# A four-layer transformer kernel with its feed-forward operands in one pass, weights dequantised on TensorE, and a new order

## What was changed

- Dequantising a unit of weights: the rounded values are left unscaled as bf16, and the transpose is a matmul by a diagonal matrix of the chunk's largest values, which GpSimd writes. The scaling by 1/448 for each operand moves into the activation behind the sum. ScalarE's multiplication back is gone.
- The result of that matmul is copied from PSUM straight into resident tiles w0 and w1 of the short float32 type. The store to DRAM, the reload and the split are gone. W0's units now come first.
- The feed-forward products take one pass, with operands of that type.
- The activations of the feed-forward layer are quantised and turned in the same way.
- Queries and keys are computed already transposed, head by head, in full float32, as are values; their splits, the transposes of queries and keys and the copies around them are gone. Scores and what follows go by groups of four heads.
- The mixing layer works on one batch of 64 rows at a time, with unpadded tables and all spectra of the context computed early.
- The router's two products are joined ahead of time into one matrix. The last update moves from GpSimd to VectorE.
- The lists of all engines are written anew.

The core of the diff:

```diff
-            def scales(dve, u):
...
-                dve.tensor_scalar(u_scale[:, r, :], u_abs[:, r, :], 0.0001, 1.0 / FP8_MAX, ALU.max, ALU.mult)\
-                dve.reciprocal(u_inv[:, r, :], u_scale[:, r, :]).then_inc(prep_scale, 1)
+            def scales(dve, first, units):
...
+                dve.tensor_tensor(u_largest[:, rows, :], u_abs[:, rows, :], few, ALU.max).then_inc(prep_scale, 1)
+                dve.reciprocal(u_inv[:, rows, :], u_largest[:, rows, :]).then_inc(prep_scale, 1)
+                dve.tensor_tensor(u_inv[:, rows, :], u_inv[:, rows, :], few, ALU.mult).then_inc(prep_scale, 1)
...
+            def diagonal(pool, u, half):
...
+                pool.tensor_tensor(u_diag[:, u % 2, part, :], ident16[:, :].unsqueeze(1).broadcast_to([P, KD, P]),
+                                   spread(u_largest[:, u, part]), ALU.mult).then_inc(prep_diag, 1)
...
             def added(dve, u):
-                dve.tensor_tensor(u_scaled[:, r, :, :], u_scaled[:, r, :, :], u_power[:, :, :], ALU.add)\
+                dve.tensor_tensor(u_q[:, u % 2, :, :], u_x[:, u % XRING, :, :], u_power[:, u % 2, :, :], ALU.add)\
...
             def rounded(dve, u):
-                dve.tensor_tensor(u_scaled[:, r, :, :], u_scaled[:, r, :, :], u_power[:, :, :], ALU.subtract)\
+                dve.tensor_tensor(u_q[:, u % 2, :, :], u_q[:, u % 2, :, :], u_power[:, u % 2, :, :], ALU.subtract)\
...
-            def dequantised(act, u):
-                for c in range(2 * KD):
-                    last = act.activation(u_scaled[:, r, c, :], u_scaled[:, r, c, :], ACT.Copy, scale=u_scale[:, r, c:c + 1])
...
             def turn(pe, u, half):
-                    last = pe.transpose(bank[7][:, k * P:(k + 1) * P], u_scaled[:, r, half * KD + k, :], ident)
+                    last = pe.matmul(bank[7][:, k * P:(k + 1) * P], u_q[:, u % 2, c, :], u_diag[:, u % 2, c, :],
+                                     start=True, stop=True)
...
             def turned(act, u, half):
-                act.copy(u_out[:, u % 2, half, :], bank[7][:, :]).then_inc(prep_T_sb, 1)
+                act.copy(w0[:, n, :] if n < KF else w1[:, n - KF, :], bank[7][:, :]).then_inc(prep_T_sb, 1)
...
             def queries(pe, t, g, heads):
-                attn_pe.product(pe, [bank[n][:, :] for n in range(3)],
-                                [lambda c, w=w: w[:, c, :, :] for w in (a_hi, a_lo)],
-                                [lambda c, n, w=w: w[:, c, n * 512:(n + 1) * 512] for w in (wqkv_hi, wqkv_lo)])\
+                for h in heads:
+                    at = (g * GROUP + h) * HD
+                    for c in range(KD):
+                        last = pe.matmul(bank[n % 2][0:HD, h * P:(h + 1) * P], wqkv[:, c, at:at + HD], a_nT[:, c, :],
+                                         start=(c == 0), stop=(c == KD - 1))
...
             def up(pe, t, g):
                 for c in range(KD):
-                    for i, j in THREE:
-                        last = pe.matmul(bank[g][:, 0:(b - a) * P].rearrange("p (u n) -> p u n", n=P),
-                                         (f_xhi, f_xlo)[i][:, c, :], (w0_hi, w0_lo)[j][:, a:b, c * P:(c + 1) * P],
+                    last = pe.matmul(bank[n % 2][:, 0:(b - a) * P].rearrange("p (u n) -> p u n", n=P),
+                                     f_xT[:, c, :], w0[:, a:b, c * P:(c + 1) * P], start=False, stop=(c == KD - 1))
...
             def down(pe, t, g):
                 for c in range(*GROUPS[g]):
-                    for i, j in THREE:
-                        last = pe.matmul(bank[7][:, :], (f_dhi, f_dlo)[i][:, c, :], (w1_hi, w1_lo)[j][:, c, :],
+                    last = pe.matmul(bank[7 - t][:, :], f_dT[:, c, :], w1[:, c, :], start=False, stop=(c == KF - 1))
```

More of the change, by code:

```diff
@@ L64, in padded, with twice @@
         return np.concatenate([m[:n - 1], m[n - 1:2 * n - 1].sum(0, keepdims=True)])
+    def twice(m):
+        return np.concatenate([m, m])
     tables = {
[L67 to L71, removed]
+        "of_context": twice(np.concatenate([spectrum(n, False), spectrum(n, True)], axis=1)),
+        "of_tokens": twice(np.concatenate([spectrum(n, False), spectrum(n, False)], axis=1)),
+        "lags": np.concatenate([back(n, False), back(n, True)]),
+        "values": twice(padded(wide)), "values_swapped": twice(padded(wide_swapped)),
+        "weights": twice(wide[:n]),
         "from128": back(2 * n, False)[:, :n], "from128_swapped": -back(2 * n, True)[:, :n],
@@ L114, in build @@
         ident = ident_sb[:, :]
+        ident16 = take("ident16", [P, P], BF16)
         gates = take("gates", [P, 4])
+        gain = take("gain", [P, 1])
         stats = take("stats", [P, T, 6])
@@ new lines, in build @@
+        f_xlargest = take("f_xlargest", [P, KD], BF16)
+        f_xinv = take("f_xinv", [P, KD])
+        f_abs = take("f_abs", [P, KF], BF16)
+        f_largest = take("f_largest", [P, KF], BF16)
+        f_inv = take("f_inv", [P, KF])
+        W0_AT = place["next"]
+        W1_AT = W0_AT + KF * D * 4
+        QKV_AT = W1_AT + KF * D * 4
+        WO_AT = QKV_AT + KD * QKV * 4
+        LOW_AT = WO_AT + WO_CHUNKS * D * 4
+        TABLES_AT = LOW_AT + 2 * KD * D * 4
+        REST_AT = TABLES_AT + (FF + D) * 2
@@ new lines, in build @@
+        w0 = carve(W0_AT, W1_AT)("w0", [P, KF, D], F32R)
+        w1 = carve(W1_AT, QKV_AT)("w1", [P, KF, D], F32R)
+        wqkv = carve(QKV_AT, WO_AT)("wqkv", [P, KD, QKV])
+        wo = carve(WO_AT, LOW_AT)("wo", [P, WO_CHUNKS, D])
+        take = carve(LOW_AT, TABLES_AT)
+        low_a = take("low_a", [P, KD, D])
+        low_b = take("low_b", [P, KD, D])
+        take = carve(LOW_AT, TABLES_AT)
+        a_p = take("a_p", [P, 2, GROUP, P])
+        a_pT = take("a_pT", [P, 2, GROUP * P])
+        a_o = take("a_o", [P, WO_CHUNKS, 2, SEQ])
@@ new lines, in build @@
+        u_power = take("u_power", [P, 2, CHUNKS, P], BF16)
+        u_q = take("u_q", [P, 2, CHUNKS, P], BF16)
+        u_diag = take("u_diag", [P, 2, CHUNKS, P], BF16)
+        take = carve(QKV_AT, WO_AT)
+        f_n = take("f_n", [P, KD, P], BF16)
+        f_x = take("f_x", [P, KD, P])
+        f_xpower = take("f_xpower", [P, KD, P], BF16)
+        f_xq = take("f_xq", [P, KD, P], BF16)
+        f_xdiag = take("f_xdiag", [P, KD, P], BF16)
+        f_xT = take("f_xT", [P, KD, P], F32R)
+        f_act = take("f_act", [P, KF, P], BF16)
@@ L336, in build @@
+        SCALED_BY = [n for n, (_, units) in enumerate(SCALE_CALLS) for _ in range(units)]
+        context_hat, context_hat_sb = sem("context_hat"), sem("context_hat_sb")
+        mix_q, mix_prod, mix_corr, mix_corr_sb, mix_top, mix_exp, mix_wT, mix_wT_sb, mix_w, mix_wprod, mix_back = (
+            sem(f"mix_{n}") for n in ("q", "prod", "corr", "corr_sb", "top", "exp", "wT", "wT_sb", "w", "wprod", "back"))
         MIXTOP = 21
+        HATS = [(0, 0), (1, 0), (0, 1), (0, 2), (1, 1), (1, 2)]
         def by_row(a):
@@ new lines, in turn, with of_weights, back @@
+                last.then_inc(mix_wT, 1)
+            def of_weights(pe, t):
+                pe.wait_ge(mix_wT_sb, t + 1)
+                for b in range(2):
+                    pe.matmul(home(t, b)[:, :], mat["weights"][rows_of(b), :], wT[rows_of(b), :],
+                              start=True, stop=True).then_inc(mix_w, 1)
+            def back(pe, t, part):
+                pe.wait_ge(mix_wprod, t * 4 + 2 * part + 2)
+                if part == 0:
+                    pe.wait_ge(context_hat_sb, 12)
+                for b in range(2):
+                    last = pe.matmul(bank[t][rows_of(b), :], mat[("from128", "from128_swapped")[part]],
+                                     wprod[:, b, part, :], start=(part == 0), stop=(part == 1))
+                if part:
+                    last.then_inc(mix_back, 1)
@@ new lines, in queries @@
+            def queries(pe, t, g, heads):
+                n = t * KV + g
+                if heads[0] == 0:
+                    pe.wait_ge(attn_nT_sb, t + 1)
+                    if n == 0:
+                        pe.wait_ge(q_loaded, 16)
+                    if n >= 2:
+                        pe.wait_ge(attn_q_sb, n - 1)
+                    elif t == 0:
+                        pe.wait_ge(updated["mix"], T)
+                for h in heads:
+                    at = (g * GROUP + h) * HD
+                    for c in range(KD):
+                        last = pe.matmul(bank[n % 2][0:HD, h * P:(h + 1) * P], wqkv[:, c, at:at + HD], a_nT[:, c, :],
+                                         start=(c == 0), stop=(c == KD - 1))
+                if heads[-1] == GROUP - 1:
+                    last.then_inc(attn_q, 1)
@@ new lines, in turn_p, with attend @@
+            def turn_p(pe, t, g):
+                n = t * KV + g
+                pe.wait_ge(attn_inv, 2 * n + 2)
+                for i in range(GROUP):
+                    last = pe.transpose(bank[2 + n % 2][:, i * P:(i + 1) * P], a_p[:, n % 2, i, :], ident)
+                last.then_inc(attn_pT, 1)
+            def attend(pe, t, g):
```

(78 more changed lines are left out.)

2106 lines of the change are left out of this document (903 added, 1203 removed).

## What the kernel has to compute

```python
# attention, 16 heads of 96, 4 key/value heads, batches of 64 queries and 128 keys
q = (latents @ Wq.T).reshape(b, q_len, H, HD)
k = (hidden @ Wk.T).reshape(b, s_len, KV, HD)      # hidden = context, latents
v = (hidden @ Wv.T).reshape(b, s_len, KV, HD)
scores = jnp.einsum('bkgqd,bksd->bkgqs', q, k) * scale
attn = jax.nn.softmax(scores.astype(jnp.float32), axis=-1)
out = jnp.einsum('bkgqs,bksd->bkgqd', attn, v)
return out.transpose(...) @ Wo.T

# feed-forward, 512 -> 1792 -> 512
def _quant_dequant_fp8(x):                          # rows, chunks of 128
    amax = jnp.max(jnp.abs(xr), axis=-1, keepdims=True)
    scale = jnp.maximum(amax, 0.0001) / FP8_MAX
    q = (xr / scale).astype(jnp.float8_e4m3fn)
    return q.astype(jnp.float32) * scale
W0d, W1d, Xd = (_quant_dequant_fp8(a) for a in (W0, W1, X))
D = jax.nn.gelu(Xd @ W0d.T + bias0, approximate=False)
Dd = _quant_dequant_fp8(D.astype(bfloat16))
E = (Dd @ W1d.T + bias1).astype(bfloat16)

x = x + tanh(g_xattn[0]) * _L0_xattn(_layernorm(x), ctx, ctx)
x = x + tanh(g_ffn[0])   * _L0_ffn(_layernorm(x), ...)
x = x + tanh(g_xattn[1]) * _L1_xattn(_layernorm(x), ctx, ...)
x = x + tanh(g_ffn[1])   * _L1_ffn(_layernorm(x), ...)
```

## Where the time went without the edit

| | |
|---|---|
| time, median of 3 runs | 261.05 us (258.07 to 261.63) |
| profiled execution, span of its slowest core | 256.1 us |
| spans of the 8 cores | 253.2 to 256.1 us |
| TensorE busy | 209.1 us (82%), 898 matmuls |
| VectorE busy | 201.0 us (78%) |
| ScalarE busy | 164.7 us (64%) |
| GpSimd busy | 46.3 us (18%) |
| moved by DMA | 31.35 MB |
| chain that ended last | VectorE 36%, TensorE 15%, issue 13%, ScalarE 13%, GpSimd 4% |

### One profiled run, no edit

One profiled execution on the slowest core, in us unless ns is written; L12 is line 12 of the kernel. 1 busy time (PEld: TensorE's weight loads), 2 busy tenths in 40 slices (PEclk: granted clock), 3 DMA queues, 4 the chain that ended last, 5 costly groups with the idle time before them and its releaser, 6 DMA issues.

```text
span 256.1 us, 3022 instructions; the slowest of 8 cores (253.2 to 256.1 us)
## 1 busy us (share of the span) xinstructions
PE 209.1 (82%) x898; PEld 139.4 (54%) x898; DVE 201.0 (78%) x382; ACT 164.7 (64%) x457; POOL 46.3 (18%) x44
## 2 busy tenths in 40 slices
PE   0269699899993999978879989994999981699991
PEld 0127273563562447968747756672666460468780
DVE  2578887899889499989999949989497999537730
ACT  2746568566964447999988999989647513233410
POOL 0101110104064100010000000010715351412243
PEclk9997869999998699999979999998699997599999
DMA  3999305980012024025893089251498000000001
GB/s 70 311 299 304 119 0 159 272 344 7 0 63 60 0 86 165 0 82 166 214 362 124 1 273 250 95 165 79 150 317 276 0 0 0 0 3 0 0 30 52
DMA packets 13858, 31.35 MB, mean 122 GB/s; under 512 B 1682, under 2 KB 1939, under 8 KB 13844
## 3 DMA queue, kind: packets, MB, share of 16 engines
q1 hardware_dynamic: 13844, 31.18, 38.5%
HBM read 23.31 MB, written 7.86 MB: 122 GB/s over the span
## 4 chain that ended last, share of the span: by engine, by line
DVE 36%; PE 15%; issue 13%; ACT 13%; POOL 4%; POOLq 1%; DVEq 0%; ACTq 0%
ACT u_scaled L299 4%; DVE u_scaled L286 3%; ACT u_scaled L267 3%; DVE u_scaled L292 3%; DVE prep_small L256 3%; DVE prep_small L253 3%; PE bank L1055 3%; PE bank L527 2%; DVE small L1168 2%; ACT a_p L872 2%; PE bank L796 2%; DVE wqkv_lo L1378 2%; DVE u_power L277 2%; PE bank L1031 2%; POOL w_lo L1226 2%
## 5 line engine op out<-in xcount | busy, mean ns | idle before, releaser
L267 ACT ACTIVATE u_scaled<-u_raw,prep_small 128x128 f32<-128x128 bf16 x112 | 35.4, 402 | 10.2 <-DVE prep_small L259 10.1
L299 ACT ACTIVATE u_scaled<-u_scaled,prep_small 128x128 f32<-128x128 f32 x112 | 34.3, 401 | 0.1
L224 POOL TENSOR_TENSOR rstd<-mv,eps_power 128x1 f32<-128x1 f32 x8 | 1.8, 225 | 132.3 <-DVE mv L212 132.3
L253 DVE TENSOR_REDUCE prep_small<-u_raw 128x8 f32<-128x1024 bf16 x14 | 17.0, 1214 | 9.6 <-DMA u_raw<-in_W 9.5
L796 PE MATMUL bank<-wo,a_o 128*128 128x512 f32 x48 | 22.2, 592 | 0.0
L312 PE MATMUL bank<-ident_sb,u_scaled 128*128 128x128 f32 x112 | 18.6, 292 | 4.2 <-ACT u_out L319 2.3
L319 ACT COPY u_out<-bank 128x512 f32<-128x512 f32 x28 | 16.6, 594 | 6.6 <-PE bank L312 6.5
L312 PEld LDWEIGHTS bank<-ident_sb,u_scaled 128*128 128x128 f32 x112 | 13.8, 149 | 12.7 <-issue 7.6
L292 DVE TENSOR_TENSOR u_scaled<-u_scaled,u_power 128x1024 f32<-128x1024 f32 x14 | 17.1, 1223 | 0.3
L286 DVE TENSOR_TENSOR u_scaled<-u_scaled,u_power 128x1024 f32<-128x1024 f32 x14 | 17.1, 1218 | 0.2
L1102 ACT ACTIVATE f_scaled<-f_act,small 128x128 f32<-128x128 bf16 x28 | 9.1, 392 | 12.4 <-DVE small L1171 12.4
(11 more groups left out here) (189 smaller groups left out, 549.5 us busy)
## 6 DMA issues: line engine op xcount, KB each, us to landing
dequantised<-u_out SPq DMA_DIRECT2D x14, 512.0 KB, 3.2
w<-dequantised SPq DMA_DIRECT2D x6, 1024.0 KB, 8.5
u_raw<-in_W SPq DMA_DIRECT2D x14, 256.0 KB, 4.6
wqkv<-in_Wqkv SPq DMA_DIRECT2D x1, 3072.0 KB, 15.9
wo<-in_Wo SPq DMA_DIRECT2D x1, 3072.0 KB, 15.2
wqkv<-in_Wqkv SPq DMA_DIRECT2D x1, 1536.0 KB, 11.0
low_a<-in_A SPq DMA_DIRECT2D x1, 1024.0 KB, 14.2
low_b<-in_B SPq DMA_DIRECT2D x1, 1024.0 KB, 16.3
```

The lines of the kernel that those rows point to most:

```text
L253: dve.tensor_reduce(u_abs[:, r, :], u_raw[:, r, :, :], AX.X, ALU.max, apply_absolute_value=True)\
L267: last = act.activation(u_scaled[:, r, c, :], u_raw[:, r, c, :], ACT.Copy, scale=u_inv[:, r, c:c + 1])
L299: last = act.activation(u_scaled[:, r, c, :], u_scaled[:, r, c, :], ACT.Copy, scale=u_scale[:, r, c:c + 1])
```

## Forecast, written ahead of the run

The prediction took VectorE's density to bound the first stretch and each tile's serial chain to limit the feed-forward saving. It summed 20 + 125 + 53 = 198 us of span, plus 5 us, to about 203 us, range 186 to 222 us.

## Timing with the edit

Change in run time: -24.1%.

The kernel after takes 197.85 us (median of 4 runs, 196.23 to 198.72) against 260.86 us for the one before. The ratio is 0.759, with a 95% interval from 0.753 to 0.766: 63 us less. The kernel before had medians from 258.4 to 260.9 us in these comparisons, so a difference in us between two comparisons carries about 2 us of doubt.

A forecast was written before the change was run, and what follows sets the result against it.

The forecast's parts named there:

- the long first stretch: From 20 to 180 us, weights prepared beside mixing, experts and attention: 160 to about 125 us at the same density of VectorE.
- VectorE 30 us lighter: First stretch: the split of Wqkv, the halved rounding, other splits, copies and tiny scale steps together take 30 us off VectorE.
- The second rounding step: VectorE's step in the first stretch, 17.1 us on float32, should halve to about 8.5 us with all operands in bf16.
- the copies of attention: First stretch: copies named among the work leaving VectorE, without a size of their own in the 30 us estimate.
- ScalarE's multiplication back, 34.3 us: First stretch: ScalarE loses its multiplication back of the weights, 34.3 us.
- The queries in full float32 are no saving: Transposed fp32 queries in attention: full float32 costs TensorE about what three short passes did.
- Two passes of three, 47.6 us: Feed-forward layer: two of three passes go, 2 x (12.9 + 10.9) = 47.6 us of TensorE.
- the tail from 76 to 53 us: Feed-forward stretch from 180 us on: 76 to 53 us, as each tile's steps stay in series and some weight units move in.
- 5 us from span to time: Whole kernel: times lie 5 us above the span, added to 198 us of span.
- Diagonals on GpSimd under 40 us: New on GpSimd: 28 + 10 diagonals at 963 ns each, under 40 us, beside the other engines.
- The slower case: Diagonals of 3 us limit every weight unit, stall VectorE and halve TensorE's clock: near 268 us; slower by over 2%, chance 0.03.

## Review

### Why the prediction came out as it did

The prediction said 203 us (186 to 222) and the kernel takes 197.85. **The main cause is the load that left VectorE (201.0 to 160.8 us busy) and TensorE (209.1 to 168.3 us busy), in new lists (the order of each engine's steps) that turn this loss of load into time.**

That the load is needed is shown on the new kernel: with both loads put back as repeated work it took 0.980 of the old kernel's time against 0.759, so about 57 of 62 us came back, and what else is new was worth only about 5 us at that load. That the load alone is not enough is shown on the old kernel. Without two of the three feed-forward passes, the multiplication back and most of the second rounding step, VectorE had 38.7 us less to do and TensorE 28.8 us less, and the time fell by 24 us only, to 234.57 us. Of the 37 us between that kernel and the new one, 29 lie in mixing and the experts. TensorE's other 12 us of load are one part of them. Mixing matmuls whose durations add up to 18.4 us cost 8.2 us when they were made twice, so the 19.0 us of duration that mixing lost would be worth some 8 us, an estimate. The rest, nearly 30 us, goes to the new lists and forms together, and no run parts them. One piece is known: it cost 8 to 10 us to finish the last of the 14 weight units ahead of the feed-forward layer. Two limits stand on the load put back: the repeated work of VectorE went into the weight units and not where the old kernel had it, and the new lists were never run with the old forms.

Point by point:

- **What bounds the long first stretch**, from 20 us to the first up product. The prediction took it to go by the density of VectorE, from 160 to 125 us. It went to 123 us, with VectorE busy 87% of it against 88% before. That VectorE holds the pace is shown from both sides: its addition made twice, 17.8 us more busy time, cost the new kernel 16.5 us, and 20.5 us less of it gave the old one 11.7 us. It is not alone: the mixing matmuls made twice, on TensorE, also cost 8.2 us.
- **VectorE 30 us lighter** in that stretch. It lost 34.0 us there, but 5.6 us of weight units only moved behind it, so that 28 us really went. The sum was near, and its parts were not. The second rounding step fell from 17.1 to 10.3 us, not to 8.5, and with slower steps beside it (the addition 17.1 to 18.7 us, the two power steps 15.6 to 19.5) all of VectorE's work on the weight units fell by 4.8 us only. Over the whole span 15.2 us came from the copies of attention, which the prediction held in one word. That the parts made up for one another is luck.
- **ScalarE's multiplication back, 34.3 us**, was the first saving named, and this step failed: taken out of the old kernel beside two of the passes it was worth 0 us (246.25 against 246.03 us). The prediction had not priced it apart, so the sum did not suffer. It was worth something only indirectly, as room: ScalarE now does copies that VectorE did before. That last link is read from the table of busy times and was not tried by itself.
- **TensorE's work in the mixing layer**, 42.7 to 23.7 us by the durations of its matmuls, stood nowhere in the prediction. The matmuls put back there, 12.9 us of busy time, cost 8.2 us, because at that point the layers hang on one another and the delay stays to the end. Of the terms left out it is the largest that a run has priced.
- **The queries in full float32 are no saving.** So it was: the query, key and value products, with the turns they needed before, are 58.9 us by their durations against 63.2.
- **Two passes of three, 47.6 us, the tail from 76 to 53 us.** The tail, from the first up product on, went to 51 us, but by two errors that cancel. The 47.6 us are a sum of matmul durations, and these overlap. The durations of both products before add up to 73.3 us; the time for which they held TensorE is 24.88 and 20.99 us, 45.9 in all (window, its length, busy time of TensorE and of its weight loads, granted clock, DMA; up product, then down product):

```profile
165.00:256.00 91.00, 24.88 (x96) 18.54 (x96) 0.90 0.25 80
165.00:256.00 91.00, 20.99 (x84) 15.31 (x84) 0.90 0.25 80
```

  After, the one pass of both holds it for 18.4 us. So 27.4 us went and not 47.6, and 27.7 us of busy time came back when the passes were put back. The other error is the overlap: the prediction took half of the saving to be hidden by the tile's serial chain. In the new kernel little was hidden: TensorE's busy time in the tail fell by 26.1 us and the tail by 24.6, and the passes put back cost 21.9 us. In the old lists the same removal, 22.8 us of busy time, gave 13.0 us. Why it gave less there stays open. The clock takes part of the gain in both. In the old kernel with one pass the tail from 203 to 240 us ran like this,

```profile
203.00:240.00 37.00, 21.71 (x69) 13.11 (x67) 20.25 (x44) 13.70 (x31) 8.72 (x11) 0.72 0.02 7
```

  a mean granted clock of 0.72, between the levels of 1.2 and 2.4 GHz, where the old tail with three passes had 0.89. A down product (from 1,792 features back to 512) took 487 ns in the median there and 389 ns with three passes. TensorE had idled for two fifths of that stretch. The new tail has 0.86, and 0.91 with the passes put back.
- **5 us from span to time.** The prediction added the distance between a median of runs and the span of one faster execution. In one and the same execution the time lies about 2 us above the slowest core's span. Of the 5 us by which the forecast was high, 3.6 lie in the span (198 against 194.4 us) and the rest here.
- **Diagonals on GpSimd under 40 us**: 42.7 us in all (33.0, 7.6 and 2.1). The slower case built on them did not come, as a diagonal took 1.04 us in the median and not 3; the mean granted clock of the slowest core even rose, from 0.926 to 0.947. But they are not free for VectorE, as the last section shows.

### What to carry to other kernels

Price a removed step by the engine it leaves, and test that engine both ways: an engine's own repeated step in the new kernel and a cut step in the old one told VectorE (16.5 us for 17.8) from ScalarE (0 us for 32) in one run each, while the busy shares, 87% for TensorE and 83% for VectorE, did not. Count a matmul group by the time for which it holds TensorE, not by the sum of its durations: here 45.9 against 73.3 us. Then look at what the relieved engine can take over from the one that paces the kernel. And when work is quantised or split in units, order the units by who needs them first, so that the last of them can run beside the layer that opens gaps: here that was worth 8 to 10 us. Last, take the load out of the old kernel as well as putting it back into the new one: only both runs together showed that nearly the same loads take 234.6 us in the old lists and 197.9 us in the new.

### What the runs showed of the hardware

**GpSimd holds VectorE up.** In the kernel before, a VectorE instruction on 8 elements a row took as long as a GpSimd subtraction on 3,072. From the timeline, start and length in us:

```profile
73.32 6.71 POOL L1378 TENSOR_TENSOR wqkv_lo<-wqkv,wqkv_hi 128x3072 fp32r<-128x3072 f32 x1 [2.32 <-ACT wqkv_hi L1385]
...
73.94 6.12 DVE L256 TENSOR_SCALAR prep_small<-prep_small 128x8 f32<-128x8 f32 x1
```

The same line took 172 ns in the median. The kernel after made those small steps out of TENSOR_TENSOR, and GpSimd now writes diagonals all along. The step that scales the inverses of the weight units shows both cases in one form, 16 elements a row, without a diagonal beside it and with one:

```profile
63.46 0.17 DVE L308 TENSOR_TENSOR u_inv<-u_inv,to_fp 128x16 f32<-128x16 f32 x1
...
93.85 1.04 POOL L317 TENSOR_TENSOR u_diag<-ident,u_largest 128x512 bf16<-128x512 bf16 x1 [3.07 <-DVE u_inv L305]
...
93.86 1.05 DVE L308 TENSOR_TENSOR u_inv<-u_inv,to_fp 128x16 f32<-128x16 f32 x1
```

In the feed-forward layer all eight such steps on 4 elements took 0.89 us, each beside a diagonal of 1.04 us. Of the steps on 2 elements, the one without a diagonal beside it took 161 ns:

```profile
L1047 DVE TENSOR_TENSOR f_inv<-f_inv,to_fp x8: 161/890/891, 146.2 to 180.8; 128x4 f32<-128x4 f32 x6, 128x2 f32<-128x2 f32 x2
```

One of the eight with its diagonal:

```profile
165.93 0.89 DVE L1007 TENSOR_TENSOR f_xinv<-f_xinv,to_fp 128x4 f32<-128x4 f32 x1
...
165.76 1.04 POOL L1078 TENSOR_TENSOR f_xdiag<-ident,f_xlargest 128x512 bf16<-128x512 bf16 x1 [0.53 <-PE bank L933]
```

The two end within 0.02 us of each other: 165.93 + 0.89 and 165.76 + 1.04. Both need the largest values, and in several pairs the diagonal starts as soon as they are there, just ahead of this step of VectorE. The tensor form has not escaped the wait; only the GpSimd instructions are shorter, about 1 us in place of 4 to 7. The Trainium skill, GPSIMD Engine Reference, section Specifications, says that GpSimd's way to SBUF is shared with VectorE, with contention when VectorE is in a two-port mode or reads two inputs from SBUF. By that rule the form with two inputs waits, and the traces agree: 1.05 against 0.17 us. The form with a single input waited as well, 6.12 against 0.172 us; whether it ran in a two-port mode no run here shows.

**Two-byte operands on every side are what speeds a TENSOR_TENSOR up.** The steps of the weight units in the kernel after, shortest, median and longest in ns:

```profile
L337 DVE TENSOR_SCALAR u_power<-u_power x14: 426/427/1179, 25.3 to 170.7; 128x1024 bf16<-128x1024 bf16 x14
L343 DVE TENSOR_TENSOR u_q<-u_x,u_power x14: 1204/1222/2082, 36.5 to 171.2; 128x1024 bf16<-128x1024 f32 x14
L348 DVE TENSOR_TENSOR u_q<-u_q,u_power x14: 659/680/1411, 40.3 to 172.4; 128x1024 bf16<-128x1024 bf16 x14
```

The subtraction, bf16 throughout, took 680 ns in the median where float32 took 1,225; the addition, which writes bf16 but reads one float32 operand, stayed at 1,222. The Trainium skill, VectorE: DVE Perf Modes, section Mode 2×_1P, asks for 16-bit types for two results a cycle; the traces agree, and the mean of 733 ns over that median comes from a few long ones, up to 1,411 ns, probably beside GpSimd.
